# First token tile's projection placed inside attention's last step, and the first expert's weight loads issued later

### What is the reference?

```python
# x: (4, 512, 512) float32; 16 heads of 128; 8 experts of 512x512x512, top 2
def attention(x, Wq, Wk, Wv, Wproj, q_w, k_w, subln_w):
    q, k, v = heads(x @ Wq), heads(x @ Wk), heads(x @ Wv)
    q, k = rmsnorm(q, q_w), rmsnorm(k, k_w)
    scores = q @ k.T / sqrt(128) - slope[h] * (i - j)      # causal
    y = rmsnorm(softmax(scores) @ v, subln_w)              # per head
    return merge_heads(y) @ Wproj                          # 2048 -> 512

def mixture(x, w_router, w_fc, w_proj):
    top_vals, top_idx = top_k(x @ w_router, 2)
    gates = softmax(top_vals)
    y[e] = square(relu(x @ w_fc[e])) @ w_proj[e]
    return sum(gates * y[top_idx])

x = layernorm(x + attention(x, ...))
out = layernorm(x + mixture(x, ...))
```

### What does the change do?

The four y tiles of token tile 0 are turned, rounded, split and projected in attention's last step, between the pieces of its four heads; four PSUM banks that the last step no longer uses hold the turned tiles, and `qt_ps` becomes the output bank that both blocks share. The last four blocks of the projection weights are loaded, rounded and split in the last attention iteration. The y rows of token tile 1 are loaded in attention as well, into the raw weight buffer, and the second block starts by turning them. Its SP queue begins with x of tile 0, then y of tile 2. POOL issues the second half of the first expert after the routing constants are in, and the first half in step 1, once tile 1 has been turned and the y rows of tile 3 are in.

```diff
+        LAST_STEP = its * TB - 1
+        turn_ps = (k_ps, q_ps, v_ps, kt_ps)
+        yt_hi, yt_lo = kt_hi[:, 0, :, :], kt_lo[:, 0, :, :]
+        last_block = (CT - 1, 0, 1, 2)
...
+                    if last:
+                        sp.wait_ge(w_ready, last_it * 3 + 3 * CT + i)
+                        sp.dma_start(w_raw[:, last_block[i], :], w_last[:, i, :]).then_inc(wp_loaded, 16)
...
+            sp.wait_ge(y_stored[0], 16 * (((NHG - 1) * NT + 2) // 2 + 2))
+            sp.wait_ge(y_turned, NHG)
+            sp.dma_start(w_raw[:, CT:2 * CT, :], y_of_tile[1]).then_inc(y_loaded[1], 16)
...
+            def round_y(g):
+                act.wait_ge(y_turned, g + 1)
+                nc.scalar.activation(yt_hi[:, g, :], turn_ps[g][:, :], ACT.Copy, scale=subln[:, 0:1])\
+                    .then_inc(yt_rounded, 1)
+            def round_last(h):
+                nc.scalar.activation(w_hi[:, proj_block((NHG - 1) * HG + h), :], w_raw[:, last_block[h], :], ACT.Copy)\
+                    .then_inc(wp_rounded, 1)
...
                     softmax(0)
                     if ahead:
                         square(ksq, k_ps, k_projected, n + 2, k_squared)
+                    else:
+                        act.wait_ge(early_loaded, 32)
+                        round_y(0)
                     keep_prob_t(0)
+                    if not ahead:
+                        round_y(1)
                     if not (last and i >= 2):
                         round_x(i % 2, it * 32 + 16 * (i // 2 + 2))
                     softmax(1)
                     if ahead:
                         square(qsq, q_ps, q_projected, n + 2, q_squared)
+                    else:
+                        round_y(2)
                     keep_prob_t(1)
+                    if not ahead:
+                        round_y(3)
...
                     softmax(2)
                     if ahead:
                         round_k(nxt, nxt_i, n + 2)
+                    else:
+                        act.wait_ge(wp_loaded, 16 * HG)
+                        round_last(0)
                     keep_prob_t(2)
+                    if not ahead:
+                        round_last(1)
                     softmax(3)
                     if ahead:
                         round_q(nxt_i, n + 2)
+                    else:
+                        round_last(2)
                     keep_prob_t(3)
                     if ahead:
                         keep_v(nxt, nxt_i, n + 2)
+                    else:
+                        round_last(3)
...
+            def split_y(g):
+                dve.wait_ge(yt_rounded, g + 1)
+                nc.vector.scalar_tensor_tensor(yt_lo[:, g, :], turn_ps[g][:, :], subln[:, 0:1],
+                                               yt_hi[:, g, :], ALU.mult, ALU.subtract).then_inc(yt_ready, 1)
+            def split_last(h):
+                dve.wait_ge(wp_rounded, h + 1)
+                blk = proj_block((NHG - 1) * HG + h)
+                nc.vector.tensor_tensor(w_lo[:, blk, :], w_raw[:, last_block[h], :], w_hi[:, blk, :],
+                                        ALU.subtract).then_inc(wp_ready, 1)
...
                     normalise(yn[:, i % 2, :], y_ps, y_r, y_rstd, n + 1, y_normed)
                     if ahead:
                         row_means(ksq, k_ms, k_squared, n + 2, k_summed)
+                    else:
+                        dve.wait_ge(early_loaded, 32)
+                        split_y(0)
                     logits(1)
                     if ahead:
                         normalise(kn[:, :], k_ps, k_r, k_rstd, n + 2, k_normed)
+                    else:
+                        split_y(1)
+                        split_y(2)
                     if not (last and i >= 2):
                         split_x(i % 2, n + 3)
                     if ahead:
@@ -455,7 +511,12 @@
                     logits(2)
                     if ahead:
                         normalise(qn[:, :], q_ps, q_r, q_rstd, n + 2, q_normed)
+                    else:
+                        split_y(3)
                     logits(3)
+                    if not ahead:
+                        for h in range(HG):
+                            split_last(h)
...
+            def turn_y(g):
+                for h in range(HG):
+                    mm = nc.tensor.transpose(turn_ps[g][:, h * P:(h + 1) * P],
+                                             w_raw[:, CT + g, h * P:(h + 1) * P], ident[:, :])
+                mm.then_inc(y_turned, 1)
+            def project_y(g):
+                pe.wait_ge(yt_ready, g + 1)
+                if g == NHG - 1:
+                    pe.wait_ge(wp_ready, HG)
+                for h in range(HG):
+                    for part in range(3):
+                        ys = (yt_hi, yt_hi, yt_lo)[part][:, g, h * P:(h + 1) * P]
+                        ws = (w_hi, w_lo, w_hi)[part][:, proj_block(g * HG + h), :]
+                        mm = nc.tensor.matmul(out_first[:, :], ys, ws, start=(g == h == part == 0),
+                                              stop=(g == NHG - 1 and h == HG - 1 and part == 2))
+                return mm
...
                         project(k_ps, 1, xb, wp).then_inc(k_projected, 1)
+                    else:
+                        pe.wait_ge(early_loaded, 32)
+                        pe.wait_ge(v_ready, n + 1)
+                        for g in range(NHG):
+                            turn_y(g)
                     turn_probs(0)
                     score(1)
                     if ahead:
@@ -569,6 +653,8 @@
                     attend(0)
                     turn_probs(1)
                     score(2)
+                    if not ahead:
+                        project_y(0)
                     if ahead:
                         pe.wait_ge(k_normed, n + 2)
                         turn(kt_ps, kn, k_turned)
@@ -580,11 +666,17 @@
                         project(v_ps, 2, xb, wp, 4, 8)
                         pe.wait_ge(q_normed, n + 2)
                         turn(qt_ps, qn[:, :], q_turned)
+                    else:
+                        project_y(1)
                     attend(2)
                     turn_probs(3)
                     if ahead:
                         project(v_ps, 2, xb, wp, 8, 12).then_inc(v_projected, 1)
+                    else:
+                        project_y(2)
                     attend(3).then_inc(y_done, 1)
+                    if not ahead:
+                        project_y(3).then_inc(projected, 1)
...
-            sp.dma_start(w_raw[:, 0:CT, :], w_last).then_inc(wp_loaded, 16)
-            load_y(1, 1)
             load_x(0, 0)
+            load_y(2, 0)
             load_x(1, 1)
-            load_y(2, 0)
             sp.dma_start(w_r[:, :, :], w_router.rearrange("(c p) e -> p c e", p=P)).then_inc(const_loaded, 16)
...
-            act.wait_ge(early_loaded, 32)
-            for g in range(NHG):
-                round_y(g, g + 1)
-            act.wait_ge(wp_loaded, 16)
-            for h in range(HG):
-                nc.scalar.activation(w_hi[:, proj_block(LAST * HG + h), :], w_raw[:, h, :], ACT.Copy)\
-                    .then_inc(wp_rounded, 1)
...
-            pool.wait_ge(y_turned, NHG)
-            load_expert(0)
             pool.wait_ge(wp_ready, HG)
+            pool.wait_ge(const_loaded, 96)
             load_expert(1)
...
+                    pool.wait_ge(y_turned, 2 * NHG)
+                    pool.wait_ge(y_loaded[1], 32)
+                    load_expert(0)
+                    split_expert(1)
                     split_expert(0)
-                    split_expert(1)
...
-            dve.wait_ge(early_loaded, 32)
-            for g in range(NHG):
-                split_y(g, g + 1)
-            for h in range(HG):
-                dve.wait_ge(wp_rounded, h + 1)
-                blk = proj_block(LAST * HG + h)
-                nc.vector.tensor_tensor(w_lo[:, blk, :], w_raw[:, h, :], w_hi[:, blk, :],
-                                        ALU.subtract).then_inc(wp_ready, 1)
...
-            pe.wait_ge(early_loaded, 32)
-            for g in range(NHG):
-                turn_y(w_raw[:, CT + g, :], g)
-
             def step(s, b, h):
                 for g in range(NHG):
                     pe.wait_ge(yt_ready, s * NHG + g + 1)
-                    if before_step(s, 1) and g == LAST:
-                        pe.wait_ge(wp_ready, HG)
-                    mm = project(b, g)
-                    if g == NHG - 1:
-                        mm.then_inc(projected, 1)
+                    if not before_step(s, 1):
+                        mm = project(b, g)
+                        if g == NHG - 1:
+                            mm.then_inc(projected, 1)
                     if not (isinstance(s, int) and s == NT - 1):
                         if g == 0:
                             pe.wait_ge(y_loaded[1 - b], 16 * h + 16)
-                        turn_y(y_raw[:, 1 - b, g, :], g)
```

(28 more changed lines are left out.)

### What did one profiled run look like?

One profiled execution on the slowest core, in us unless ns is written; L12 is line 12 of the kernel. 1 busy time (PEld: TensorE's weight loads), 2 busy tenths in 40 slices (PEclk: granted clock), 3 DMA queues, 4 the chain that ended last, 5 costly groups with the idle time before them and its releaser, 6 DMA issues. The chain is left out here.

```text
span 1501.2 us, 26424 instructions
## 1 busy us (share of the span) xinstructions
PE 1431.0 (95%) x7936; PEld 1209.1 (81%) x7937; DVE 767.0 (51%) x1782; ACT 727.5 (48%) x1633; POOL 420.2 (28%) x413
## 2 busy tenths in 40 slices
PE   7999999999999999999999999699999949999994
PEld 5888888888888888888888888588888737888883
DVE  6555555655555655555556555345555433333334
ACT  5565655655655655656556555322222213333334
POOL 1222212121221212122112212143233334353465
PEclk9999999999999999999999999899999969999997
DMA  4111011111111111111111111455455365757599
GB/s 156 45 47 62 29 63 49 42 61 51 42 49 63 30 61 39 52 56 34 63 49 42 58 53 50 173 188 210 159 191 189 119 178 205 286 198 263 142 191 230
DMA packets 71980, 160.24 MB, mean 107 GB/s; under 512 B 14096, under 2 KB 14736, under 8 KB 69520
## 3 DMA queue, kind: packets, MB, share of 16 engines
q1 hardware_dynamic: 61168, 109.55, 22.5%
q0 software_dynamic: 10784, 50.36, 10.7%
HBM read 107.36 MB, written 52.52 MB: 107 GB/s over the span
## 5 line engine op out<-in xcount | busy, mean ns | idle before, releaser
L320 POOL TENSOR_TENSOR small<-small,half 128x4 f32<-128x4 f32 x193 | 194.6, 1008 | 762.3 <-DVE small L349 762.3
L437 DVE CUSTOM_DVE_ANT_0 logit<-score_ps,bias 128x128 f32<-128x128 f32 (+3 forms) x256 | 124.8, 488 | 156.9 <-PE score_ps L534 118.8
L272 ACT ACTIVATE prob<-logit,small 128x128 f32<-128x128 f32 (+3 forms) x256 | 144.2, 563 | 118.6 <-DVE small L437 114.8
L547 PEld LDWEIGHTS y_ps<-vs,prob_t 128*128 128x128 f32 x1280 | 174.8, 191 | 21.9 <-ACT prob_t L279 4.5
L547 PE MATMUL y_ps<-vs,prob_t 128*128 (+1 forms) x1280 | 185.1, 275 | 1.0 <-ACT prob_t L279 0.7
L279 ACT ACTIVATE prob_t<-prob_ps 128x128 f32<-128x128 f32 (+3 forms) x256 | 111.5, 436 | 53.3 <-PE prob_ps L540 52.3
L767 ACT ACTIVATE yt_hi<-turn_ps,subln 128x512 fp32r<-128x512 f32 x64 | 44.0, 688 | 166.6 <-PE turn_ps L1033 153.6
L540 PE MATMUL prob_ps<-ident,prob 128*128 128x128 f32 x640 | 112.7, 274 | 3.3 <-ACT prob L272 3.2
L491 PE MATMUL k_ps<-w_hi,x_hi 128*128 (+1 forms) x256 | 103.7, 405 | 6.2 <-DVE w_lo L388 6.2
L1042 PE MATMUL out_ps<-w_hi,yt_hi 128*128 128x512 f32 x256 | 107.4, 420 | 0.0
L491 PE MATMUL v_ps<-w_hi,x_hi 128*128 (+1 forms) x256 | 106.9, 418 | 0.0
(11 more groups left out here) (188 smaller groups left out, 3262.4 us busy)
## 6 DMA issues: line engine op xcount, KB each, us to landing
y_scratch<-x_now SPq DMA_DIRECT2D x65, 256.0 KB, 2.9
x_raw<-in_x_t SPq DMA_DIRECT2D x64, 256.0 KB, 2.8
y_raw<-y_scratch SPq DMA_DIRECT2D x15, 1024.0 KB
w_raw<-in_w_experts POOLq DMA_DIRECT2D x7, 2048.0 KB, 8.4
w_hi<-in_w_experts POOLq DMA_DIRECT2D x7, 2048.0 KB, 13.6
w_raw<-in_w_all SPq DMA_DIRECT2D x16, 768.0 KB, 5.8
slots_y<-zeros SPq DMA_DIRECT2D x13, 768.0 KB
y_raw<-slots_x SPq DMA_DIRECT2D x39, 256.0 KB
```

The costliest lines, as they stand in the source:

```text
L272: nc.scalar.activation(prob[:, 0:width], logit[:, 0:width], ACT.Exp, scale=-1.0, bias=least[:, h:h + 1], accum_out=row_sum[:, (i % 2) * HG ...
L320: nc.gpsimd.tensor_tensor(r, ms, half[:, :], ALU.pow).then_inc(ready, 1)
L437: nc.vector.tensor_tensor_reduce(out=logit[:, 0:width], in0=score_ps[:, 0:width], in1=bias[:, h, T - width:T], scale=1.0, scalar=3e38, op0 ...
L547: mm = nc.tensor.matmul(y_ps[:, h * D:(h + 1) * D], prob_t[:, j * P:(j + 1) * P], one(vs[:, bass.ds(now, 1), j, h * D:(h + 1) * D]), start ...
```

### How fast was the old version?

| | |
|---|---|
| median of 3 runs | 1503.79 us (1501.75 to 1504.51) |
| profiled execution | 1502.81 us |
| its span | 1501.2 us |
| PE busy | 1431.0 us (95%) |
| PE weight loads busy | 1209.1 us (81%) |
| DVE busy | 767.0 us (51%) |
| ACT busy | 727.5 us (48%) |
| POOL busy | 420.2 us (28%) |
| chain that ended last | PE 31%, DMA 2%, DVE, POOL and ACT 1% each (the parts that the page lists) |

### What did the forecast say?

Waits at the seam, neither PE nor bytes alone, set the pace, on a path through PE to the end. Up to 17.5 us gained less 6 gives 11.5 us less: 1492.3 us, range 1487.5 to 1497.5.

### Did it help?

New time over old: 0.9972, so close to no change.

The kernel after takes 1499.22 us (median of 12 runs, 1497.55 to 1501.78) against 1503.80 us before (12 runs, 1501.22 to 1506.54): ratio 0.9972, 95% interval 0.9964 to 0.9979, so 3.2 to 5.4 us less. The forecast was 11.5 us less. The profile of the kernel after is of the execution that took 1497.55 us, the lowest of its 12.

A forecast was written before the change was run, and what follows sets the result against it.

The forecast's parts named there:

- The direction: Whole kernel: faster by over 0.2% with chance 0.88, within 0.2% 0.07, slower 0.05.
- Attention's last step with the filler: Attention's last step, lasting 14.5 us: last attend ends near 961.5, block change near 965.7, step 1 can start near 968.2.
- The start of step 1 before: Seam before the change: last projection group at 982.31, step 1 near 985.7; so up to 17.5 us earlier after.
- The wait for the constants: Step 1's first x1: constants in at 975, PE waits until about 979; 3 us lost, with tile 2's rows.
- POOL behind the late loads: Tile 1's layer norm: POOL, held by later expert loads and splits, delays it by some 3 us.
- That the expert's loads are held back: Second block's loads: without the expert's loads ahead, the constants arrive at 975, against 983.98 read for before.

### Why was the prediction wrong?

The direction held; the size did not. The forecast was 1492.3 us (1487.5 to 1497.5) and the kernel takes 1499.22 us against 1503.80 us, ratio 0.9972 (0.9964 to 0.9979). A second measurement on another chip gave 1499.93 us against 1502.39 us, ratio 0.9986 (0.9975 to 0.9997).

**Main cause.** The change moves PE's second token step forward by 9 to 12 us, but not the moment at which POOL is done with the first expert. POOL splits that expert's weights ahead of the inverse deviation of token tile 1; the layer norm that makes x1 of this tile, and PE's turning of it, wait for that value. Before, the splits ended at 996.99 us and PE asked for that x1 at 1004.28 us. The operations between need 1.4 us, so the slack was about 5.9 us. After, the splits end at 996.7 us in both traces, held there by expert loads that the change issues later (the last four begin at 991.66 us, after a wait of 0.96 us for their load). PE asks at 995.2 us in one trace and at 992.0 us in the other, and x1 is ready at about 998 us in both. PE waits 2.86 us and 6.17 us, the longer time with a granted clock of 0.69 and 0.63 behind it. With all eight splits set behind that inverse deviation, and nothing else changed but two of POOL's steps written out of their loop for it, the kernel took 1494.00 us beside 1499.93 us for the changed kernel on the same chip. With four of them there it took 1493.42 us, ratio 0.9945 to the kernel before.

**Attention's last step with the filler** (the projection of tile 0 placed between its heads). The prediction had the last attend end near 961.5, the second block's first turn at 965.7 and step 1 at 968.2. Measured: an attend from 960.60 for 1.05 us, 965.86 and 968.05. Right; the filler fits.

**The start of step 1 before.** The prediction took the matmul group at 982.31 us for the last of token step 0 and added a group and a turn, so that step 1 would have started at 985.7 us. This step failed: the last group of step 0 started at 979.07 us, and 982.31 us is step 1 itself. The gain there was 14.3 us, not 17.5 us. The turns between the groups, four per step, would have shown it if counted. This error alone would have left a forecast of 1495.5 us, inside the range.

**The wait for the constants.** Forecast: constants in at 975, x1 at 979, 3 us lost. Measured: DVE takes them at 974.50, PE turns x1 at 977.99, and the lead (how much earlier PE reaches the same mark than before) fell from 14.3 to 10.8 us, so 3.4 us with the wait for tile 2's rows (0.74 us). Right in size, with one misreading: the prediction has the constants arrive at 983.98 us before, but that is when DVE came to them, and the row shows no wait. In the kernel before they were late for nobody. Moving the constants ahead of the y rows removed this wait and gave ratio 0.9984, no better: the constants are also what releases the expert's load, and PE then waited 5.77 us for the rows.

**POOL behind the late loads.** Forecast: it delays tile 1's layer norm and costs 3 us. This is the term that was mis-sized: moving POOL's eight splits out of the way gave 5.9 us, with a wait of 2.71 us for DVE still in that kernel. At the forecast's 3 us the time would be some 2.9 us lower, about 1496.3 us, and inside the range. In one trace the term took 3.1 us of the lead, but PE had already lost 1.5 us to a lower clock and stood 0.7 us at a wait for DVE. That trace is of the lowest of its 12 times. In the other, which had neither, the term took 8.9 us, 2.2 us of them in twelve matmuls at the lower clock behind the wait. It was set down as a fixed cost, while it is a fixed time: what PE gains ahead of it is lost at it. That the first trace comes out at the forecast's 3 us is luck.

**That the expert's loads are held back.** The prediction let the constants come early because these loads were held until the constants are in. Shown: the filler with the loads not held took 1503.71 us against 1501.88 us before, ratio 1.0014, with the constants at 984.01 us and a wait of 11.87 us. Held loads without the filler gave 0.9987, as much as the whole change in its second measurement (0.9986); what the filler adds while POOL's splits stay where they are is not shown clear of noise. In the loaded stretches (970 to 990 us of the kernel after) the share of the DMA engines is 0.99 to 1.07, so an earlier load of one kind is a later one of another. The Trainium skill, "DMA: Bandwidth & Descriptors", section "Issuing engines are not separate DMA queues", says that loads issued by SP, ACT and POOL run on the same 16 DMA engines and interleave. The traces agree: loads issued by POOL moved SP's constants from 974.50 to 984.01 us.

Put together from measured terms, 14.3 us gained, less 3.4 us at the first x1 and 5.9 us at POOL's splits, leaves 5.0 us as an estimate; the two measurements gave 4.6 and 2.5 us.

### What carries over to other kernels?

When a change moves an engine's work forward, list what that engine will ask of the others further on, and by what those are pinned: slack of 5.9 us before is a wait as soon as the work comes 9 us earlier. In the program of one engine, long work that nobody needs soon goes behind the short operation that the bottleneck needs next. And count groups by a mark that occurs a known number of times per step before a start is read off a timeline.

### What did the runs show of the hardware that was not expected?

Short DVE operations stretch beside POOL's splits (1.26 us each). In the kernel with all splits moved, a cast of 128x2 took 1.10 us, where the next copy beside it took 0.16 us, and the layer norm of 128x512 took 1.56 us, against 0.55 us in the kernel after. With a copy of 1.27 us beside them the excess is 3.0 us, and PE waited 2.71 us. The kernel before had such operations too (a cast of 1.32 us at 995.68), with a wait of PE of 0.64 us behind them. The Trainium skill, "SBUF — State Buffer", section "Who interferes with whom", says that DVE operations of the kinds copy, cast and `tensor_scalar` can take the port pair that DVE shares with GpSimd, which is an exclusive lock: the later one blocks until the first is through. The traces agree in kind, as the excess of each (0.9 to 1.1 us) is below the length of one split.

The clock does not follow the length of the wait in any plain way: behind a wait of 2.25 us PE ran at 0.71 in 980 to 985, behind one of 2.29 us in another execution of the same kernel at 1.00; behind 6.17 us it ran at 0.69 and 0.63, and behind 2.86 us at 1.00. A value of 0.50 is the level of 1.2 GHz, 1.00 that of 2.4 GHz, and between them a stretch has both. The first case cost 1.5 us: twelve matmuls took 4.4 us instead of 2.9 us.
